# Row maxima turned by VectorE, bias copies in small pieces, three staged tiles: a three-layer attention kernel on one core

## What was changed

- The row maxima are put into a 128x32 tile and turned by VectorE in blocks of 32 rows; TensorE's turn and ScalarE's copy are gone. The k_staged tile holds -1 instead of 1 in the rows that meet the maxima, so they need no negation. GpSimd splits 128x32 instead of 16x128, and four DMAs instead of one carry the parts to DRAM.
- The copies of the bias: 64 + 32 pieces instead of 16 + 8, one at each of the steps 0, 1, 2, 6 and 7 of every eight; the cut and kept near tiles go in eight DMAs each, one a step, at other steps than before.
- q_staged and k_staged have three buffers instead of two, and a unit is loaded two units ahead. To make room, two scratch tiles are folded into others.
- The scatter issues one of its eight indirect DMAs at each of eight steps, 13 to 20 after the route step, instead of all at 16; the expert trips begin four steps later.

```diff
-CUTS = 4
-NEAR_STEPS = [8 * w + 5 for w in (WINDOWS, 2 * WINDOWS - 3, 2 * WINDOWS - 2, 2 * WINDOWS - 1)]
+STAGED = 3
+CUTS = 16
+QUIET = (0, 1, 2, 6, 7)
+STRIP_CUTS = 8
+NEAR_STEPS = [8 * w + 5 for w in (WINDOWS + 3, WINDOWS + 5, WINDOWS + 7, 2 * WINDOWS + 3)]
+CUT_LOADS = 8
...
-    return route_step(n, b) + 22 + 4 * trip
+    return route_step(n, b) + 26 + 4 * trip
...
     def carry_max(sp, u, half):
         sp.wait_ge(max_parts, u * 2 + half + 1)
-        sp.dma_start(k.max_dram, neg_parts[:, :, :]).then_inc(max_out, 16)
-        sp.wait_ge(max_out, (u * 2 + half + 1) * 16)
+        for g in range(4):
+            sp.dma_start(k.max_dram[:, :, g * 32:g * 32 + 32], row_parts[g * 32:g * 32 + 16, :, :]).then_inc(max_out, 16)
+        sp.wait_ge(max_out, (u * 2 + half + 1) * 64)
...
-        piece = step // 8 * 2 + step % 8 - 1
-        if step % 8 in (1, 2) and piece < QUADS * CUTS:
+        if step % 8 in QUIET:
+            piece = step // 8 * len(QUIET) + QUIET.index(step % 8)
...
-            shear_near(sp, *divmod(piece, CUTS))
-        if step % 8 in (1, 2) and QUADS * CUTS <= piece < QUADS * CUTS + QUADS * 2:
-            shear_strip(sp, *divmod(piece - QUADS * CUTS, 2))
+            if piece < QUADS * CUTS:
+                shear_near(sp, *divmod(piece, CUTS))
+            elif piece < QUADS * (CUTS + STRIP_CUTS):
+                shear_strip(sp, *divmod(piece - QUADS * CUTS, STRIP_CUTS))
         for quad in range(QUADS):
-            if step == NEAR_STEPS[quad] - 4:
-                cut_near(sp, quad)
-            if step == NEAR_STEPS[quad] + 5:
-                keep_near(sp, quad)
+            since = step - NEAR_STEPS[quad]
+            if -1 - CUT_LOADS <= since < -1:
+                cut_near(sp, quad, since + 1 + CUT_LOADS)
+            if 7 <= since < 15:
+                keep_near(sp, quad, since - 7)
...
         for n, b in SETS:
-            if step == route_step(n, b) + 16:
-                pool_scatter(pool, n, b)
+            if 0 <= step - route_step(n, b) - 13 < KT:
+                pool_scatter(pool, n, b, step - route_step(n, b) - 13)
...
-    def pe_turn(pe, u, half):
-        bank = open_bank(pe, "turn", u, half)
-        pe.wait_ge(row_maxed, u * 2 + half + 1)
-        pe.transpose(bank[0:16, 0:P], row_max[:, :], k.ident[:, :]).then_inc(scored, 1)
...
-    def act_turned_max(act, u, half):
-        bank = take(act, "turn", u, half)
-        if u * 2 + half:
-            act.wait_ge(max_parts, u * 2 + half)
-        act.activation(neg[:, :], bank[0:16, 0:P], ACT.Copy, scale=-1.0).then_inc(taken, 1)
...
+    def dve_turn(dve, u, half):
+        dve.wait_ge(row_maxed, u * 2 + half + 1)
+        if u * 2 + half:
+            dve.wait_ge(max_parts, u * 2 + half)
+        dve.transpose(turned[:, :], row_max[:, :]).then_inc(max_turned, 1)
...
     def dve_step(dve, u, t):
         dve_next_max(dve, u, t, 0)
+        if t == LAG + 1:
+            dve_turn(dve, u, 1)
+        if t == LAG + KT + 1 and u + 1 < UNITS:
+            dve_turn(dve, u + 1, 0)
...
-                    if t == 0 and 0 < u < UNITS - 1:
-                        sp.wait_ge(scored, seat["exp", u - 1, EXP_TILES - 1] + 1)
-                        load_unit(sp, u + 1)
+                    if t == 0 and u < UNITS - 1:
+                        if u:
+                            sp.wait_ge(scored, seat["exp", u - 1, EXP_TILES - 1] + 1)
+                        if u + 2 < UNITS:
+                            load_unit(sp, u + 2)
...
-            for p in range(2):
-                dve_link(dve, dve.memset(k.kst[p][:, :, :], 1.0))
+            for p in range(STAGED):
+                dve_link(dve, dve.memset(k.kst[p][:, :, :], -1.0))
+            dve_link(dve, dve.memset(row_max[:, :], 0.0))
```

More of the change, by code:

```diff
@@ L58 @@
 FIRST_MAX = MAX_PAIRS - 2 * LAG
-SEMAPHORES = 80
+STAGED = 3
+SEMAPHORES = 96
 STAGES = 3
@@ L147, in build @@
         k.minus_half = sb("minus_half", [P, 4])
-        k.qst = [sb(f"q_staged{p}", [P, 2, N], BF16) for p in range(2)]
-        k.kst = [sb(f"k_staged{p}", [P, 2, N], BF16) for p in range(2)]
+        k.qst = [sb(f"q_staged{p}", [P, 2, N], BF16) for p in range(STAGED)]
+        k.kst = [sb(f"k_staged{p}", [P, 2, N], BF16) for p in range(STAGED)]
         k.psum_all = ctx.enter_context(nc.psum_tensor("psum", [P, 8, 512], F32))
@@ L197, in taken_places @@
             put(what, *key)
-    put("turn", 0, 0)
     for step in range(LAST_STEP):
@@ L203, in taken_places @@
                 put("exp", u, e)
[L204 to L207, removed]
         if step % KT == 2 and KT < step <= STEPS + 2:
@@ L236, in stages @@
     c, w = k.consts, k.w
-    staged = [k.sem(f"a_staged{p}") for p in range(2)]
+    staged = [k.sem(f"a_staged{p}") for p in range(STAGED)]
     strips_in = [k.sem(f"a_strips_in{p}") for p in range(2)]
@@ L240, in stages @@
     near_cut, near_set, near_kept = k.sem("near_cut"), k.sem("near_set"), k.sem("near_kept")
-    sheared, strips_cut, ident_ready = k.sem("sheared"), k.sem("strips_cut"), k.sem("ident_ready")
+    sheared = [k.sem(f"sheared{quad}") for quad in range(QUADS)]
+    strips_cut, ident_ready = k.sem("strips_cut"), k.sem("ident_ready")
     filled, drained, far_added, row_maxed = k.sem("filled"), k.sem("drained"), k.sem("far_added"), k.sem("row_maxed")
+    max_turned = k.sem("max_turned")
     max_parts, max_out, max_rows = k.sem("max_parts"), k.sem("max_out"), k.sem("max_rows")
@@ L252, in stages @@
     p_bn, p_stats, p_normed, p_split, p_stored = (k.sem(f"p_{s}") for s in ("bn", "stats", "normed", "split", "stored"))
-    o_added, o_bn, o_stats, o_normed = (k.sem(f"o_{s}") for s in ("added", "bn", "stats", "normed"))
+    o_added, o_kept, o_bn, o_stats, o_normed = (k.sem(f"o_{s}") for s in ("added", "kept", "bn", "stats", "normed"))
     hot_ready, routed = k.sem("hot_ready"), k.sem("routed")
@@ L266, in stages @@
     maxes = [k.sb(f"maxes{p}", [P, 2, 4, 4, 2]) for p in range(2)]
[L267 to L270, removed]
+    row_max = k.sb("row_max", [P, 32])
+    turned, max_rest = k.sb("max_turned", [P, 32]), k.sb("max_rest", [P, 32])
+    row_parts = k.sb("max_parts", [P, 3, 32], BF16)
     ident_b = k.sb("ident_b", [P, P], BF16)
@@ L307, in stages @@
     qk = k.sb("p_qk", [P, 2, HALF])
-    rest = k.sb("p_rest", [P, 2, HALF])
     part = k.sb("p_part", [P, 3, 2, HALF], BF16)
@@ L312, in stages @@
     attended = k.sb("o_attended", [P, 4, C])
-    z, z_half = k.sb("o_z", [P, 4, C]), k.sb("o_z_half", [P, 4, C])
+    z = k.sb("o_z", [P, 4, C])
     z_bn6, z_mv, z_rstd = k.sb("o_bn6", [P, 4, 6]), k.sb("o_mean_var", [P, 4, 2]), k.sb("o_rstd", [P, 4])
@@ L364, in loads_before @@
     def loads_before(u):
-        return sum(6 if is_mid(v) else 4 for v in range(u % 2, u + 1, 2))
+        return sum(6 if is_mid(v) else 4 for v in range(u % STAGED, u + 1, STAGED))
     stores_issued = [0]
@@ L439, in load_unit @@
     def load_unit(sp, u):
-        b, quad, p = batch_of(u), u % QUADS, u % 2
+        b, quad, p = batch_of(u), u % QUADS, u % STAGED
         assert stores_issued[0] > project_index[stage_of(u), b, 1]
@@ L469, in carry_max @@
             at = (j % 2) * HEAD_ROWS + MAX_AT
-            sp.dma_start(k.qst[u % 2][at:at + MAX_ROWS, j // 2, half * HALF:(half + 1) * HALF].rearrange(
+            sp.dma_start(k.qst[u % STAGED][at:at + MAX_ROWS, j // 2, half * HALF:(half + 1) * HALF].rearrange(
                 "r (t c) -> r t c", t=4), src[:, j, :, :]).then_inc(max_rows, 16)
         sp.wait_ge(max_rows, (u * 2 + half + 1) * 64)
[L474 to L481, removed]
@@ L483, in shear_strip @@
-    def shear_strip(sp, quad, pair):
-        sp.dma_start(k.strips[quad].rearrange("p j c -> j p c")[2 * pair:2 * pair + 2], bass.AP(
-            k.strip_dram.tensor, (quad * 4 + 2 * pair) * RELS + P + STRIP_AT, [[RELS, 2], [-1, P], [1, STRIP]])
-                     ).then_inc(strips_cut, 16)
[L490 to L496, removed]
@@ L498, in keep_near, with shear_near, shear_strip @@
-    def keep_near(sp, quad):
+    def shear_near(sp, quad, piece):
+        run, o, p = NEAR // 8 * NEAR_SET, piece // 4 * 2, piece % 4 * 32
+        sp.dma_start(k.cuts[quad].rearrange("p (o e) -> o p e", o=8)[o:o + 2, p:p + 32],
+                     bass.AP(k.window.tensor, (quad * WINDOW + WINDOW // 2 - MARGIN - p) * NEAR_SET + o * run,
+                             [[run, 2], [-NEAR_SET, 32], [1, run]])).then_inc(sheared[quad], 16)
+    def shear_strip(sp, quad, piece):
+        j, p = piece // 4 * 2, piece % 4 * 32
+        sp.dma_start(k.strips[quad].rearrange("p j c -> j p c")[j:j + 2, p:p + 32], bass.AP(
+            k.strip_dram.tensor, (quad * 4 + j) * RELS + P + STRIP_AT - p, [[RELS, 2], [-1, 32], [1, STRIP]])
+                     ).then_inc(strips_cut, 16)
@@ L500, in keep_near, with cut_near @@
+    def cut_near(sp, quad, piece):
+        if piece == 0:
+            sp.wait_ge(sheared[quad], CUTS * 16)
+            if quad:
+                sp.wait_ge(near_set, quad)
+        run = NEAR // CUT_LOADS * NEAR_SET
```

(105 more changed lines are left out.)

## The program it belongs to

```python
def ffn_layer(x):                      # stages 0 and 2
    x = x + msa(layernorm(x, ln1_w, ln1_b), w_qkv, w_proj)       # softmax(q k^T * scale) v
    x = x + moe_mlp(layernorm(x, ln2_w, ln2_b), gate_w, gate_b, w1, w2)   # one expert of 8 per token
    return x

def attention(x):                      # stage 1
    scores = einsum('bhqd,bhkd->bhqk', q, k) * scale + relative_bias      # 32 buckets
    return einsum('bhqk,bhkd->bhqd', softmax(scores), v) @ w_proj.T + b_proj

x = x + 0.5 * ffn_layer(layernorm(x))
x = x + attention(layernorm(x))
x = x + 0.5 * ffn_layer(layernorm(x))
```

## The kernel as it stood

| | |
|---|---|
| time, median of 3 runs | 2724.23 us (2721.51 to 2727.82) |
| the profiled execution | 2727.33 us, span 2725.5 us |
| TensorE matmul busy | 2410.9 us (88%) |
| ScalarE busy | 2036.9 us (75%) |
| VectorE busy | 1947.1 us (71%) |
| GpSimd busy | 853.9 us (31%) |
| chain that ended last | PE 54%, DVE 13%, issue 7%, SPq 7%, ACT 7%, DMA 7%, POOL 4% |

### Its profile

The page is one execution under the profiler, slowest core; times in us unless marked ns, Lnnn a source line. Parts: engine busy times, 40 slices in busy tenths (PEclk is TensorE's granted clock), DMA queues, the critical chain, the costliest instruction groups (busy, mean ns, idle before and its releaser), DMA issues.

```text
span 2725.5 us, 63337 instructions
## 1 busy us (share of the span) xinstructions
PE 2410.9 (88%) x25036; PEld 941.9 (35%) x25036; DVE 1947.1 (71%) x3158; ACT 2036.9 (75%) x3822; POOL 853.9 (31%) x1087
## 2 busy tenths in 40 slices
PE   3888668999999999999999999999899999999824
PEld 1222122533433543443333333332233433433424
DVE  6866657588679678668778788789898588688000
ACT  1666557888889877777777777789888888888711
POOL 1343341462262251323432312213141043043151
PEclk7788888999999999999999999999999999999957
DMA  5223322822522633633423331301112403403324
GB/s 136 68 94 108 106 79 90 243 63 50 135 74 59 190 107 108 185 109 115 126 94 125 112 116 64 102 15 29 58 26 71 117 17 91 116 14 91 92 53 131
DMA packets 233728, 257.42 MB, mean 94 GB/s; under 512 B 24860, under 2 KB 190044, under 8 KB 228792
## 3 DMA queue, kind: packets, MB, share of 16 engines
q1 hardware_dynamic: 222168, 244.98, 30.6%
q0 software_dynamic: 11264, 8.40, 1.8%
HBM read 189.54 MB, written 76.15 MB: 97 GB/s over the span
## 4 chain that ended last, share of the span: by engine, by line
PE 54%; DVE 13%; issue 7%; SPq 7%; ACT 7%; DMA 7%; POOL 4%; POOLq 0%; ACTq 0%; DVEq 0%
PE psum L899 18%; PE psum L820 10%; DVE maxes L1214 9%; PE psum L861 9%; SPq L516 4%; PE psum L882 4%; PE psum L1038 4%; ACT probs L1090 4%; DMA neg_max<-neg_parts 3%; PE psum L1027 2%; DVE biased L1219 2%; PE psum L842 2%; ACT L1090 2%; DMA k_parts<-p_part 2%; PE psum L954 1%
## 5 line engine op out<-in xcount | busy, mean ns | idle before, releaser
L1090 ACT ACTIVATE probs<-psum 128x512 f32<-128x512 f32 x3072 | 1658.5, 598 | 350.7 <-PE psum L861 200.5
L1214 DVE TENSOR_REDUCE maxes<-psum 128x2 f32<-128x1024 f32 x1216 | 1435.1, 1219 | 444.4 <-PE psum L820 439.4
L899 PE MATMUL psum<-probs,v_ones 128*9 128x256 f32 (+1 forms) x11520 | 948.0, 401 | 0.1
L861 PE MATMUL psum<-q_staged,k_staged 51*128 51x512 bf16 (+1 forms) x3072 | 652.5, 386 | 115.6 <-DMA q_staged<-neg_max 72.5
L820 PE MATMUL psum<-k_staged,q_staged 48*128 48x512 bf16 x3072 | 612.8, 396 | 79.1 <-DVE maxes L1214 38.3
L1219 DVE CUSTOM_DVE_ANT_0 biased<-psum,strips 128x512 bf16<-128x512 f32 x640 | 413.1, 687 | 122.3 <-PE psum L820 105.8
L636 POOL CAST neg_parts<-neg_row_max 16x128 bf16<-16x128 f32 x96 | 27.0, 281 | 1442.3 <-ACT neg_row_max L1115 1442.3
L820 PEld LDWEIGHTS psum<-k_staged,q_staged 48*128 48x128 bf16 x3072 | 148.0, 93 | 714.0 <-issue 335.9
L861 PEld LDWEIGHTS psum<-q_staged,k_staged 51*128 51x128 bf16 (+1 forms) x3072 | 256.9, 95 | 278.4 <-ACT probs L1090 114.8
L899 PEld LDWEIGHTS psum<-probs,v_ones 128*9 128x9 f32 x11520 | 171.2, 88 | 397.7 <-issue 271.6
L1027 PE MATMUL psum<-m_yt,m_w 128*128 128x128 f32 x960 | 129.9, 297 | 26.9 <-DMA m_w<-in_w 26.9
(11 more groups left out here) (144 smaller groups left out, 1598.1 us busy)
## 6 DMA issues: line engine op xcount, KB each, us to landing
m_w<-in_w SPq DMA_DIRECT2D x240, 256.0 KB, 3.3
near<-bias_near SPq DMA_DIRECT2D x16, 1920.0 KB, 9.8
q_staged<-q_parts SPq DMA_DIRECT2D x96, 192.0 KB
k_staged<-k_parts SPq DMA_DIRECT2D x96, 192.0 KB
strips<-bias_strips SPq DMA_DIRECT2D x16, 1152.0 KB, 5.7
q_parts<-p_part SPq DMA_DIRECT2D x24, 384.0 KB
k_parts<-p_part SPq DMA_DIRECT2D x24, 384.0 KB
bias_cuts<-bias_window SPq DMA_DIRECT2D x16, 480.0 KB
```

The lines of the kernel that those rows point to most:

```text
L861: mm_ = pe.matmul(bank[:, :], k.kst[p][rows_, j // 2, kt * P:(kt + 1) * P], k.qst[p][rows_, j // 2, half * HALF:(half + 1) * HALF], start= ...
L899: last = pe.matmul(heads_bank[32 * j:32 * j + VC, columns], k.v[:, batch_of(u) * KT + kt, u % QUADS * 4 + j, :], probs[:, step % 3 * 4 + j ...
L1090: act.activation(probs[:, step % 3 * 4 + e % 4, :], bank[:, :], ACT.Exp).then_inc(taken, 1)
L1214: dve.reduce_max(maxes[u % 2][:, half, 2 * i:2 * i + 2, t, chunk], slot, AX.X).then_inc(drained, 1)
```

## On the chip

Run time went down by 1.6%.

The changed kernel takes 2683.4 us (median of 8 runs, 2672.24 to 2693.87) against 2725.79 us before (8 runs): ratio 0.9842, 95% interval 0.9824 to 0.9861, so 42 us less. The profiled execution has a span of 2687.4 us.

The account below looks back on a forecast made before the run. The first part is held by the row maxima's trip through DRAM, not by an engine. 2724 - 60 - 15 - 8 - 5 + 2 = 2638 us, given as 2643 as some stall survives; 2605 to 2690 eight times in ten.

Parts of the forecast that it names:

- The stall of the maxima: TensorE's score matmuls waiting for the row maxima's trip through DRAM, 76 to 500 us: some 60 of 72.5 us go.
- The clock: TensorE's matmuls in the stretch with the waits, at clock 0.87 against 1.00 next: about 15 us won.
- the queue has drained when the maxima come: On the queue shared by bias copies and maxima: copies cut to a quarter and moved away remove some 60 us.
- its rival: Pieces last over more steps, the carry still lands behind them, VectorE pays 20 us in full: about 2745 us; slower 0.07.
- The turn: Turning the maxima on VectorE frees 96 x 278 ns on TensorE, 96 x 250 ns on ScalarE; only 5 us counted.
- the further DMA issues fit the carry's slack: Carry of the maxima to DRAM: its three further DMA issues fit the slack, with no time added in the sum.
- nearly as full as TensorE in the undisturbed steps: VectorE's load in undisturbed steps, with 20 us of turn work put there: reason for counting only 5 us won.
- The third staged tile: Loading a unit earlier removes short waits for k_staged and far_rows, about 8 us; the start's 19.2 us wait stays.
- The third memset: At the start of the kernel: adds about 2 us.
- Scatter by steps and later trips: Scatter issued by steps and later expert trips: cost nothing that ends the run.

## Afterwards

### Why the forecast was right in direction, with a gain nearly twice too large

**Main cause.** The kernel is 42 us faster because the copies of the bias go through SyncE's queue in small pieces, away from the row maxima. Before, maxima that otherwise land 1.4 us after their issue came back 6.7 us after it behind two large copies. With the small pieces alone the kernel took 2679.9 us, ratio 0.9837 (0.9821 to 0.9854), as fast as the whole change (0.9842). TensorE's waits for the maxima fell from 72.5 us to 6.2 us there, and to 19.2 us in the whole change.

**The stall of the maxima: right.** It was forecast that 60 of 72.5 us would go. In the whole change 53 us went, and at step 96, before the first batch's expert trips, it was 84 us ahead, as much as the whole forecast (2724 to 2643, 81 us).

**The clock: won early, lost again.** 15 us were forecast. Up to step 96 TensorE's granted clock rose from 0.86 to 0.97, and its matmuls took 253.9 us instead of 280.3. In steps 96 to 216 the clock fell from 0.99 to 0.92, and they took 384.6 us instead of 367.8. Over the whole run it was 0.948 before and 0.947 after, and the matmuls became only 22.2 us shorter, less than the 26.7 us of the turn that are gone. With the small pieces alone, where the turn stays, they became 13.3 us shorter (2410.9 to 2397.6 us), close to the forecast's 15.

**The step that failed: the copies were followed only as far as the maxima.** The forecast said that the queue has drained when the maxima come, and ended there; its sum had no cost for the moved copies elsewhere, and only its rival had the pieces last longer. The pieces are as many bytes as before, and at five in every eight steps the last one goes at step 152 instead of 90. So they run into the expert trips of the first batch, whose tokens and weights go through the same queue. Between steps 96 and 216 the whole change gave back 51 us. With the small pieces alone, steps 104 to 136 took 151.7 us, against 116.9 before. With the 32 pieces of bias_strips moved behind these trips they took 120.2 us, the waits for tokens there fell from 19.6 us to 2.8 us, and the kernel took 2660.2 us (ratio 0.9757), 20 us less for one moved loop. In the whole change the same move made these steps 22 us shorter and the next 72 steps 11 us longer, and the end came only 4 us earlier, which is within the noise. So there the strips are a part of what is given back, and not all of it.

**The near tiles: not seen at all.** The near tiles are the parts of the bias that GpSimd fills; the change makes them at other steps, in eight DMAs each. The forecast had no term for that. Before, three of the four tiles were made during the expert trips of the first batch, when a step is long and GpSimd has little to do, and that cost nothing that the trace shows (116.9 us for steps 104 to 136 with three tiles in them, 122.2 us for the second batch's same steps, 168 to 200, without any). Beside the strips' pieces they did cost: in the changed kernel the first expert tokens waited 15.4 us, and 2.9 us once the tiles were spread over other steps, with the strips' pieces where they were. But spread they made the kernel 25 us slower (2708.1 us): the waits for the maxima rose from 19.2 to 36.9 us, and those for GpSimd's output norm from 27.2 to 51.8 us, with 14 us of near-tile copies in front of it in the trace. With those 32 pieces moved behind the first trips in both, the whole change was still 19.5 us slower than the small pieces alone. How much of this is the near tiles' and how much the turn's, the third tile's or the scatter's was not separated, and that cause stays open.

**The turn: sign wrong, size small.** 5 us were to be won; alone it cost 5 us (2728.8 us, ratio 1.002, interval 1.0007 to 1.0034). 278 ns of TensorE and 250 ns of ScalarE became 202 ns of VectorE, but the four DMAs lengthened the carry to DRAM from 1.4 to 3.7 us (medians). TensorE's waits for the maxima grew from 72.5 to 85.5 us and those for far_rows, loads of the next unit, from 4.5 to 11.5 us. That the further DMA issues fit the carry's slack was wrong where there was no slack. The forecast counted only 5 us because it took VectorE for nearly as full as TensorE in the undisturbed steps; from 500 to 960 us before the change VectorE was busy 345 of 460 us and TensorE 434, so that reason does not hold either.

**The third staged tile: its waits went, its worth is not shown.** The waits for loads of the next unit (k_staged and far_rows) beyond the start's, 10.8 us, are gone (8 us forecast). It was not run alone. The third memset, forecast at 2 us, took 1.76 us, and the first step begins 2.4 us later.

**Scatter by steps and later trips: not shown to cost anything.** The small pieces alone have neither, and lose the same stretch; the changed kernel with the near tiles spread has both, and takes 123.6 us for steps 104 to 136.

### What to carry to other kernels

A transfer that is moved out of one consumer's way can land in another's, if all share a queue: list everything that the queue carries in the steps where the pieces will now run, and let the pieces pause where loads on the path are issued. Compare two traces by progress and not by time; between the two traces a net of 38 us (42 by the medians) was 84 won, 51 lost and 5 won again, and the table by steps says where. Work that costs nothing in a long, loosely filled stretch (the near tiles in the expert trips) should stay there.

### What was not expected of the hardware

VectorE stands still while GpSimd copies, for some operations and not for others. After the change the first near tile is filled while VectorE places the tokens. First VectorE, then GpSimd, same microseconds:

```profile
354.25 4.56 DVE L1453 TENSOR_SCALAR best<-best 128x15 f32<-128x15 f32 x1
358.72 1.21 DVE L1209 TENSOR_REDUCE maxes<-psum 128x2 f32<-128x1024 f32 x1
359.86 3.79 DVE L1455 CAST tile_expert<-best 128x15 int32<-128x15 f32 x1
```

```profile
353.87 4.91 POOL L634 COPY near<-near 128x2688 bf16<-128x2688 bf16 x1
358.72 4.89 POOL L635 COPY near<-near 128x2688 bf16<-128x2688 bf16 x1
```

Operations of 15 elements, 0.16 us elsewhere in this run (the median), took 4.56 and 3.79 us, and each ended 0.03 us after a copy of GpSimd's did (the copies at 358.78 and 363.61). The reduction from PSUM between them took its usual 1.21 us. Three more at the last near tile took 2.2, 2.5 and 3.9 us; together the five lost 16 us, and TensorE waited up to 3.8 us for VectorE. The Trainium skill tells this in "SBUF — State Buffer" (who interferes with whom): copies, casts and tensor_scalar on VectorE, and operations with two inputs in SBUF, can need a port pair that GpSimd shares, and whoever comes second is blocked until the other's instruction ends, while a reduction never is. The trace agrees with it, 4.56 us against 1.21 us. It is a cost of the near tiles' new steps (93 and 157); in the kernel before, the only VectorE operations that overlapped such a copy were 25 reductions from PSUM, and none took over 0.01 us more than the median.
